# Attention and a gated feed-forward on eight cores: rows owned in runs of 64, products of zeros at the start, a last store in three pieces

**Trace summary.** One profiled execution on the slowest core, in us unless ns is written; L12 is line 12 of the kernel. 1 busy time (PEld: TensorE's weight loads), 2 busy tenths in 40 slices (PEclk: granted clock), 3 DMA queues, 4 the chain that ended last, 5 costly groups with the idle time before them and its releaser, 6 DMA issues.

```text
span 3338.6 us, 39684 instructions; the slowest of 8 cores (3336.4 to 3338.6 us)
## 1 busy us (share of the span) xinstructions
PE 3301.8 (99%) x15792; PEld 1529.0 (46%) x15792; DVE 1383.1 (41%) x1718; ACT 415.5 (12%) x520; POOL 222.2 (7%) x303
## 2 busy tenths in 40 slices
PE   7999999999999999999999999999999999999998
PEld 4555444444444444444444444444444444444443
DVE  1510165455555555555655555655530111110102
ACT  2510033211111111111111111111100000100100
POOL 2000133000000000000000000000000000000000
PEclk9999999999999999999999999999999999999999
DMA  9787685455555444444544545544476586676861
GB/s 157 124 129 110 159 219 189 101 90 89 90 90 89 87 86 86 87 86 89 85 88 90 90 89 90 90 90 87 100 218 215 186 277 217 215 241 203 274 215 51
DMA packets 194293, 448.36 MB, mean 134 GB/s; under 512 B 45056, under 2 KB 135296, under 8 KB 164736
## 3 DMA queue, kind: packets, MB, share of 16 engines
q0 software_dynamic: 40560, 186.80, 33.9%
q1 hardware_dynamic: 151248, 242.77, 23.4%
q10 hardware_dynamic: 2304, 16.25, 1.3%
HBM read 489.95 MB, written 98.57 MB: 176 GB/s over the span
## 4 chain that ended last, share of the span: by engine, by line
PE 97%; DMA 2%; issue 0%; POOL 0%; DVE 0%; ACT 0%; DVEq 0%; ACTq 0%; POOLq 0%
PE lower L388 26%; PE lower L375 26%; PE lower L415 13%; PE upper L415 12%; PE lower L309 7%; PE lower L346 7%; PE upper L431 2%; PE upper L358 2%; DMA xT<-xT 2%; PE lower L215 1%; PE upper L276 1%; PE lower L211 1%; PE upper L291 0%; DVE Praw L457 0%; POOL xT L716 0%
## 5 line engine op out<-in xcount | busy, mean ns | idle before, releaser
L388 PE MATMUL lower<-y1t,w3b 128*128 128x512 bf16 x4096 | 925.8, 379 | 0.0
L375 PE MATMUL lower<-y1t,w1b 128*128 128x512 bf16 x4096 | 925.8, 379 | 0.0
L555 DVE TENSOR_TENSOR fly<-fly 128x1024 f32<-128x1024 f32 x512 | 614.5, 1221 | 20.0
L375 PEld LDWEIGHTS lower<-y1t,w1b 128*128 128x128 bf16 x4096 | 400.8, 98 | 483.3
L388 PEld LDWEIGHTS lower<-y1t,w3b 128*128 128x128 bf16 x4096 | 400.8, 98 | 483.3
L415 PE MATMUL lower<-w2h,hd 128*128 128x512 bf16 x2048 | 443.3, 379 | 0.0
L415 PE MATMUL upper<-w2h,hd 128*128 128x512 bf16 x1792 | 387.9, 379 | 0.0
L680 ACT ACTIVATE silu<-lower 128x512 bf16<-128x512 f32 x256 | 152.8, 597 | 1575.4 <-PE lower L375 1575.3
L415 PEld LDWEIGHTS lower<-w2h,hd 128*128 128x128 bf16 x2048 | 200.4, 98 | 241.6
L555 DVE TENSOR_TENSOR fly<-upper,fly 128x1024 f32<-128x1024 f32 x128 | 150.8, 1220 | 307.7 <-ACT fly L688 307.7
L584 DVE TENSOR_TENSOR hstg<-silu,lower 128x512 bf16<-128x512 bf16 x192 | 131.6, 686 | 339.7 <-PE lower L388 339.7
(11 more groups left out here) (64 smaller groups left out, 1125.3 us busy)
## 6 DMA issues: line engine op xcount, KB each, us to landing
w2h<-w2p SPq DMA_DIRECT2D x120, 1024.0 KB, 5.5
w1b<-w1tp POOLq DMA_DIRECT2D x64, 512.0 KB, 6.6
w3b<-w3tp POOLq DMA_DIRECT2D x64, 512.0 KB, 6.1
tin<-w2ch POOLq DMA_DIRECT2D x64, 512.0 KB, 9.3
w2p<-tout SPq DMA_DIRECT2D x64, 512.0 KB, 3.6
hid<-hstg SPq DMA_DIRECT2D x192, 128.0 KB, 1.8
hd<-hid POOLq DMA_DIRECT2D x24, 1024.0 KB, 8.3
xT<-xT POOLq DMA_DIRECT2D x32, 512.0 KB, 15.2
```

The source lines that it names most:

```text
L375: ins = t.matmul(up[n % 2], w1b[hc % 2][:, k * 128:(k + 1) * 128], y1t[:, k * TQ + n * 512:k * TQ + n * 512 + 512], start=(k == 0), stop=( ...
L388: ins = t.matmul(up[2 + n % 2], w3b[hc % 2][:, k * 128:(k + 1) * 128], y1t[:, k * TQ + n * 512:k * TQ + n * 512 + 512], start=(k == 0), st ...
L555: ins = v.tensor_tensor(dst, lo, hi, (ALU.add, ALU.subtract)[op])
```

**Starting point.**

| | before |
|---|---|
| median of 3 runs | 3340.71 us |
| profiled execution, its span | 3340.16 us, 3338.6 us |
| spans of the eight cores | 3336.4 to 3338.6 us |
| PE, PEld busy | 99%, 46% |
| DVE, ACT, POOL busy | 41%, 12%, 7% |
| chain that ended last: PE, DMA, the rest | 97%, 2%, 1% |
| line 309 (values): products, busy, idle before them | 1280, 236.4 us, 1.4 us |
| line 211 (states, 256 columns): idle before them in the first 700 us | 22.0 us, of it 21.7 us for transfers of xT |
| granted clock of TensorE at 0 to 20, 20 to 40, 40 to 60 us | 0.97, 0.86, 1.00 |
| bytes moved in the first of 40 slices | 157 GB/s |

**Reference program.**

```python
state, action = x @ Ws, x @ Wa                    # x [4, 4096, 2048], rank 256
w = softmax(causal(state @ action.T / 16))        # row i sees keys 0..i
x = layernorm(x + (w @ x) @ Wo.T + bo)
h = silu(x @ W1.T) * (x @ W3.T)                   # 8192 hidden
x = layernorm(x + fwht(h) @ W2.T)                 # Walsh-Hadamard transform over the 8192
```

**Patch.** A core owns two runs of 64 rows in every 256, rows 0-63 and 192-255 or rows 64-191, instead of one run of 128. The keys of a pair follow in the same manner, and the mask with them. So the visible queries of a key block begin at a multiple of 64, and one core's worst case over both kinds of core is what the program computes. VectorE clears a tile, and TensorE multiplies it with itself 42 times before the first quarter of keys and 15 times after each of the first three. The load of h128 moves from ahead of chunk 1 to behind chunk 7. The last tile is scaled and stored as columns 0-767 (ScalarE), 768-1279 and 1280-2047 (VectorE, from mean and reciprocal deviation).

```diff
+        zero = at("zero", 120, 128 + 512, BF16)
...
-                    ins = t.matmul(pj[grp][:, 0:256].rearrange("p (a b) -> p a b", a=2), w,
-                                   x.rearrange("p (a o b) -> p a o b", a=2, o=2)[:, :, 0, :],
+                    ins = t.matmul(pj[grp][:, 0:256].rearrange("p (a b) -> p a b", a=4), w,
+                                   x.rearrange("p (a o b) -> p a o b", a=4, o=2)[:, :, 0, :],
...
+            def idle_products(n):
+                for _ in range(n):
+                    t.matmul(sc[1], zero[:, 0:128], zero[:, 128:640], start=True, stop=True, skip_group_check=True)
+            t.wait_ge(dv_zero, 1)
+            idle_products(42)
             for q in range(4):
                 t.wait_ge(ld_x0[q], 32)
                 for grp in range(4):
                     proj_part(t, 0, grp, range(4 * q, 4 * q + 4), q == 3)
+                if q < 3:
+                    idle_products(15)
...
                 for kb in range(8 * q + 8):
-                    q0 = 128 * max(0, (kb - 8 * q) // 2)
+                    q0 = 64 * max(0, kb - 8 * q)
                     ins = t.matmul(bank[a % 4][:, q0:512],
...
+            v.memset(zero[:], 0.0).then_inc(dv_zero, 1)
...
-            v.wait_ge(dv_ln, 2 * NTILE)
-            z = zb[15 % 4][:, 1024:2048]
-            v.tensor_scalar(z, z, col(RSTD), col(NMR), ALU.mult, ALU.add).then_inc(dv_end, 1)
+            after_own()
+            for a, b in ((768, 1280), (1280, 2048)):
+                z = zb[15 % 4][:, a:b]
+                v.tensor_scalar(z, z, mv[:, 6:7], col(RSTD), ALU.subtract, ALU.mult).then_inc(dv_end, 1)
...
-                w = 1024 if mc == 15 else D
+                w = 768 if mc == 15 else D
...
-            g.dma_start(out=h128_bf[:], in_=d_h128).then_inc(ld_const, 16)
             for c in range(1, 8):
...
+            g.dma_start(out=h128_bf[:], in_=d_h128).then_inc(ld_h128, 16)
...
-            s.wait_ge(dv_end, 1)
-            s.dma_start(out=d_out[15 * 128:16 * 128, 1024:2048], in_=zb[15 % 4][:, 1024:2048]).then_inc(st_end, 16)
+            for i, (a, b) in enumerate(((768, 1280), (1280, 2048))):
+                s.wait_ge(dv_end, i + 1)
+                s.dma_start(out=d_out[15 * 128:16 * 128, a:b], in_=zb[15 % 4][:, a:b]).then_inc(st_end, 16)
...
+    owns = ((0, 3), (1, 2))
+    def key_rows(P):
+        lo, hi = owns[P]
+        return np.concatenate([np.arange(r * 64, (r + 1) * 64) for r in (lo, 1 - lo, hi, 5 - hi)])
+    def query_rows(P):
+        return np.concatenate([np.arange(r * 64, (r + 1) * 64) for r in owns[P]])
```

More of the change, by code:

```diff
@@ L159, in build_nc @@
         tp = [bank[4 + i].bitcast(BF16) for i in range(2)]
-        ld_const = sem("ld_const")
+        ld_const, ld_h128 = sem("ld_const"), sem("ld_h128")
+        dv_zero = sem("dv_zero")
         ld_t = [sem(f"ld_t{i}") for i in range(2)]
@@ L313, in values @@
                 ins.then_inc(pe_av, 1)
-            t.wait_ge(ld_const, 48)
+            t.wait_ge(ld_const, 32)
             for c in range(1, 9):
@@ L354, in transform @@
                 t.wait_ge(ld_t[i % 2], 16 * (i // 2 + 1))
+                if i == 0:
+                    t.wait_ge(ld_h128, 16)
                 if i:
@@ L850, in _ @@
                     s.dma_start(out=hd0[:, x * 4096:(x + 1) * 4096], in_=d_w2p[3, x]).then_inc(ld_w2l, 16)
-            s.wait_ge(dv_end, 1)
-            s.dma_start(out=d_out[15 * 128:16 * 128, 1024:2048], in_=zb[15 % 4][:, 1024:2048]).then_inc(st_end, 16)
-            s.wait_ge(st_end, 16)
+            for i, (a, b) in enumerate(((768, 1280), (1280, 2048))):
+                s.wait_ge(dv_end, i + 1)
+                s.dma_start(out=d_out[15 * 128:16 * 128, a:b], in_=zb[15 % 4][:, a:b]).then_inc(st_end, 16)
+            s.wait_ge(st_end, 32)
             for i in range(4):
@@ L897 @@
     ident = np.eye(128, dtype=np.float32)
-    qi, ki = np.arange(128)[:, None], np.arange(128)[None, :]
-    tri = np.where(ki <= qi, 0.0, NEG).astype(np.float32)
-    mask_p = [np.concatenate([tri, np.full((128, 128), off, np.float32)], axis=1) for off in (0.0, NEG)]
+    owns = ((0, 3), (1, 2))
[4 more added lines that the diff above has]
+        return np.concatenate([np.arange(r * 64, (r + 1) * 64) for r in owns[P]])
+    mask_p = [np.where(key_rows(P)[None, :] <= query_rows(P)[:, None], 0.0, NEG).astype(np.float32)
+              for P in range(2)]
     nc = _get_nc()
@@ L907 @@
         b, P = c // 2, c % 2
-        own = [2 * g + 1 - P for g in range(NTILE)]
-        order = [t for g in range(NTILE) for t in (2 * g + 1 - P, 2 * g + P)]
-        perm = np.concatenate([np.arange(t * 128, (t + 1) * 128) for t in own])
-        keys = np.concatenate([np.arange(t * 128, (t + 1) * 128) for t in order])
+        pairs = 256 * np.arange(NTILE)[:, None]
+        perm = (pairs + query_rows(P)[None, :]).reshape(-1)
+        keys = (pairs + key_rows(P)[None, :]).reshape(-1)
         perms.append((b, perm))
```

**Estimate beforehand.** TensorE, busy 99% of the span, was taken to bound the kernel. Savings of 7.0 + 0.4 + 0.4 = 7.8 us gave 3332.9, or 6.0 us with costly 64-wide products 3334.7; forecast 3333.4 us, range 3331.8 to 3336.0.

**Effect.** Change in run time: -0.24%.

The changed kernel takes 3332.31 us (median of 10 runs) against 3340.49 us for the kernel before (10 runs at its side): 8.2 us less. The ratio is 0.9976, with a 95% interval of 0.9966 to 0.9985.

The account below looks back on a forecast made before the run.

Parts of the forecast that it names:

- The columns: Values product: 256 of 2,560 columns fewer in each of 64 groups, at 0.426 ns a column, saves 7.0 us.
- The doubt about the 64-wide product: Values product: weight loads cost at most 55 ns; at that, each group keeps 27 ns and 5.2 us are saved.
- The zeros: First chunk: they should raise the clock, but TensorE still waits for chunk 1's own transfer, which they don't hasten.
- The load of h128 behind the keys: Start: its 64 KB leave the queue ahead of chunk 1's transfer, worth 0.4 us at 157 GB/s.
- The last tile in three pieces: End: ScalarE scales 768 columns instead of 1,024, its store leaves about 0.3 us earlier; 0.4 us counted with the smaller pieces.
- The strongest way to slower: Start: clock stays low while 87 zeros run, first chunk ends some 20 us later, time near 3354 us; slower 0.03.

**Why the prediction was right.**

The forecast was 3333.4 us, between a sum of 7.8 us (3332.9 us) and one of 6.0 us in case the narrowest products cost more than their columns; measured were 3332.31 us, 8.2 us less than before. The main cause of the 8.2 us is the narrower values product. With the old widths put back and all else as changed, the stretch from the first value product to the first output product is 251.80 instead of 245.19 us and the kernel is within the interval of the kernel before (ratio 0.9996); with the ownership and the narrow widths alone, it is 6.4 us faster than the kernel before beside it.

- The columns, forecast at 7.0 us: 6.6 us measured. The forecast multiplied 64 times 256 columns by 0.426 ns, the distance of eight products over their columns. That contains a few ns per product which stay when a product gets narrower; without them, at the higher clock level of 2.4 GHz, it is 6.83 us. The last 58 groups gave all of theirs, 106.7 ns each; the first six, between scores and transposes, gave 6.61 - 6.19 = 0.4 instead of 0.64 us, and why they gave less no run here shows.
- The doubt about the 64-wide product, that weight loads might hold it at 55 ns, is settled: at 55 instead of 64 / 2.4 = 27 ns a group would have saved 28 ns less, 79 ns, and it saved 106.7; in the trace the next product starts 28 ns after a 64-wide one. The 0.5 us by which the forecast stayed under its sum for this doubt were not needed. The Trainium skill ("TensorE: Matmul & The Clock Gate", section "Back-to-back issue gap") gives, for a product taken by itself, 134 cycles at 128 columns (56 ns at 2.4 GHz) and about 60 at up to 64 columns (25 ns); the 55 ns of the transposes agree, and the 28 ns lie near. The same section gives about 81 ns for 128 columns in a sustained stream of weight loads and products, which this trace doesn't bear out: its 128-wide products, each with its own weight load, are 55 to 56 ns apart.
- The zeros, forecast at nothing: nothing gained. They did raise the granted clock between 20 and 40 us from 0.86 to 1.00, and eight 256-wide products of chunk 0 from 1.87 to 1.03 us. But the next chunk's transfer was the later of the two: its last quarter started at 45.63 us before and 45.58 us after. Without the zeros the first value product came no later (144.73 against 145.09 us), and two kernels that differ in the zeros alone took 3330.99 us with them and 3330.86 us without.
- The load of h128 behind the keys, forecast at 0.4 us: when only this was moved, 0.46 us at the first value product of one execution and 0.37 us in the mean span over all runs.
- The last tile in three pieces, forecast at 0.4 us: 9.66 instead of 10.08 us from the last product to the end, on the mean of three and five kernels.
- Not in the forecast: 0.3 us from VectorE. One memset at its start, and TensorE's wait for it, cut an idle time of 0.42 us before the last block of scores to 0.07 us, and the stretch of the values fell from 245.50 to 245.15 us with that alone. In the changed kernel it is worth 6.9 - 6.6 = 0.3 us. It nearly makes up for the 0.4 us by which the columns fell short of their 7.0 us, and that is luck.
- The strongest way to slower, a clock that stays low while zeros run and holds the start back by some 20 us, did not come: 42 zeros took 10.5 us, not the 17.6 us of 0.42 us each.

The terms add to 6.6 + 0.3 + 0.4 and 0.4 to 0.5 us for h128, 7.7 to 7.8 us with nothing for the zeros; the mean span of the eight cores fell by 7.7 us from the one profiled execution to the other. The median time fell by 8.2 us, half a us more. That the profiled execution of the changed kernel is one of its longer ones makes up 0.3 us of it: its mean span is 3330.02 us, and 3329.73 us over eight executions. The rest is not explained.

**What to carry to other kernels.**

Where TensorE runs without gaps, count the columns it multiplies for nothing: an ownership or a tile edge that halves the step of a causal mask takes columns away at their full price, down to 64 columns here. Here a faster clock in the first chunk was worth nothing, because TensorE then waited for the next transfers; look at the first waits behind the place that becomes faster. For differences below a microsecond compare starts of the same instruction on all cores, not medians.

**What was not expected.**

One extra instruction at the head of VectorE's program (one memset, 0.6 us) took away a pause of 0.42 us some 160 us later. The pause stood before the instruction that reads the last block of scores, whose input was ready: the product that adds the mask, for which it waits, began 0.75 us earlier (163.71 us, the instruction 164.46 us), and without the pause 0.41 us are enough (163.30 to 163.71 us). That the memset does it is shown by the run that added it, and the wait for it, alone; how it does so no run here shows.
